# FFN bias of the last batch added by TensorE instead of GpSimd, with a new order of the last stage, in an adaLN transformer block

**Trace summary.** How to read it: one execution, slowest core, us unless ns; L and a number is a source line. 1 busy time by engine, 2 the same in 40 slices (tenths; PEclk the granted TensorE clock), 3 DMA queues, 4 the chain that set the end, 5 groups by cost and what they waited for, 6 DMA issues and landing times.

```text
span 1025.9 us, 13520 instructions
## 1 busy us (share of the span) xinstructions
PE 993.4 (97%) x4556; PEld 798.8 (78%) x4556; DVE 784.4 (76%) x1531; ACT 590.7 (58%) x972; POOL 465.0 (45%) x439
## 2 busy tenths in 40 slices
PE   6999999999999999999999999999999999999987
PEld 2567887888888888888888888888887787777775
DVE  5678759776859778685967778696776878789787
ACT  3334567655566466556646566574655766855832
POOL 0001322734518082552808254270825455576776
PEclk9999999999999999999999999999999999999999
DMA  8738555515134352533434252353423124443211
GB/s 301 283 123 289 205 205 196 195 42 195 66 128 146 123 185 94 178 140 128 142 121 165 88 193 66 132 230 114 165 96 141 61 83 138 150 154 124 62 51 72
DMA packets 47348, 147.99 MB, mean 144 GB/s; under 512 B 4632, under 2 KB 4632, under 8 KB 37552
## 3 DMA queue, kind: packets, MB, share of 16 engines
q1 hardware_dynamic: 47280, 147.14, 40.0%
HBM read 90.46 MB, written 56.66 MB: 143 GB/s over the span
## 4 chain that ended last, share of the span: by engine, by line
PE 79%; DVE 9%; issue 4%; ACT 4%; POOL 2%; DMA 2%; SPq 0%; ACTq 0%; DVEq 0%; POOLq 0%
PE kvq_ps L377 42%; PE o_ps L377 24%; PE ta_ps L395 3%; PE ta_ps L377 3%; PE tx_ps L475 2%; PE o_ps L496 2%; DVE h L1478 1%; DVE hu_lo L1436 1%; DVE y L1505 1%; PE o_ps L465 1%; DVE amax L1485 1%; DMA wof<-wmod 1%; ACT xr L755 1%; ACT xr L752 1%; DMA xa<-x 1%
## 5 line engine op out<-in xcount | busy, mean ns | idle before, releaser
L377 PE MATMUL kvq_ps<-hu_hi,w_hi 128*128 128x512 f32 x512 | 202.7, 396 | 1.4 <-DVE ek L1378 1.0
L377 PE MATMUL kvq_ps<-hu_lo,w_hi 128*128 128x512 f32 x512 | 199.7, 390 | 0.0
L377 PE MATMUL kvq_ps<-hu_hi,w_lo 128*128 128x512 f32 x512 | 199.5, 390 | 0.0
L1133 POOL TENSOR_TENSOR g<-g,rows 128x512 f32<-128x512 f32 x52 | 73.0, 1411 | 252.9 <-ACT g L792 252.9
L377 PEld LDWEIGHTS kvq_ps<-hu_hi,w_hi 128*128 128x128 f32 x512 | 96.2, 188 | 21.4 <-DVE ek L1378 1.4
L1147 POOL TENSOR_TENSOR h<-h,rows 128x512 f32<-128x512 f32 x64 | 94.5, 1478 | 39.4 <-ACT h L801 39.4
L377 PEld LDWEIGHTS kvq_ps<-hu_lo,w_hi 128*128 128x128 f32 x512 | 96.1, 188 | 20.4
L377 PEld LDWEIGHTS kvq_ps<-hu_hi,w_lo 128*128 128x128 f32 x512 | 96.3, 188 | 19.1
L1151 POOL TENSOR_TENSOR h<-y,s 128x512 f32<-128x512 fp8e4 x64 | 82.7, 1293 | 62.6 <-DVE y L1505 62.6
L377 PE MATMUL o_ps<-wd_hi,xd_hi 128*128 128x512 f32 x256 | 103.0, 402 | 1.3 <-DVE xd_lo L1513 1.1
L1411 DVE SCALAR_TENSOR_TENSOR xr<-kvq_ps,b_all,xr 128x512 f32<-128x512 f32 x64 | 47.9, 749 | 71.7 <-ACT xr L757 71.4
(11 more groups left out here) (177 smaller groups left out, 2279.9 us busy)
## 6 DMA issues: line engine op xcount, KB each, us to landing
xa<-x SPq DMA_DIRECT2D x16, 1024.0 KB, 7.0
h_spill<-hu_hi SPq DMA_DIRECT2D x16, 1024.0 KB, 9.0
h_spill<-hu_lo SPq DMA_DIRECT2D x16, 1024.0 KB, 11.0
hq_hi<-h_spill SPq DMA_DIRECT2D x16, 1024.0 KB, 4.8
hq_lo<-h_spill SPq DMA_DIRECT2D x16, 1024.0 KB, 7.0
misc<-x SPq DMA_DIRECT2D x64, 256.0 KB, 2.6
out<-g SPq DMA_DIRECT2D x52, 256.0 KB, 2.0
rows<-mod_rows SPq DMA_DIRECT2D x16, 256.0 KB, 3.9
```

Source lines behind the costliest of these rows:

```text
L377: last = pe.matmul(psum, a, b, start=start and m == 0, stop=stop and m == len(parts) - 1)
L1133: nc.gpsimd.tensor_tensor(gt(b)[:, t, :], gt(b)[:, t, :], rows[:, GA, :], ALU.mult).then_inc(gg_ok, 1)
```

**Timings so far.**

- median of 3 runs: 1028.32 us (1026.95 to 1029.2)
- the profiled execution's own time, and its span: 1027.66 us, 1025.9 us
- TensorE matmuls (PE) busy: 993.4 us, 97%
- VectorE (DVE) busy: 784.4 us, 76%
- ScalarE (ACT) busy: 590.7 us, 58%
- GpSimd (POOL) busy: 465.0 us, 45%
- `add_bias` of chunks in `g`, L1160: 52 calls, 1392 ns each
- the chain that ended last: PE 79%, DVE 9%, issue 4%, ACT 4%, POOL 2%, DMA 2%

**Computes.**

```python
# x: 4 x 2048 x 512, all float32; every weight is 512 x 512
sa, ca, ga, sb, cb, gb = six rows of 512 per batch, from silu(c) @ wmod
h = layernorm(x) * (1 + ca) + sa
Q, K = elu(h @ Wq + bq) + 1, elu(h @ Wk + bk) + 1
value = h @ Wv + bv
KV, Ksum = sum over the sequence of K * value and of K
V = Q * KV / (Q * Ksum + 1e-6)
x = x + ga * gelu(V @ Wo + bo)
h = layernorm(x) * (1 + cb) + sb
# xq, xs: blocks of 32 on a 6-bit grid, and their scales; wq, ws the same of the weight
x = x + gb * ((xq * xs) @ (wq * ws).T + bias)
```

**Modification.** For the four chunks of the last batch (12 to 15) the bias row is written as a high and a low part into `brow`, a piece of the key weight's tile that is free by then, and one more matmul with the selection matrix `sel` ends each group of `ffn`. `add_bias` of these 16 groups goes away. The rows SB and GBB of the last batch are loaded at other places of the DMA queue. The written-out order of the last stage is new on ScalarE, GpSimd and VectorE, from chunk 10 on; TensorE's order stays as it was.

```diff
+        def bias_by_matmul(b):
+            return b // CB == NB - 1
+        brow = w_hi[:, K_, 0, :]
 ...
                 load_xb(b, 3)
+                if b == NCH - CB:
+                    load_row(NB - 1, SB)
                 load_xb(b + 1, 0)
 ...
+                if b == NCH - CB:
+                    load_row(NB - 1, GBB)
                 store(b - 1, 0)
 ...
-                if b == NCH - BLAG:
-                    load_row(NB - 1, SB)
-                    load_row(NB - 1, GBB)
 ...
-                product(o_ps[t % 2][:, :],
+                last = product(o_ps[t % 2][:, :],
                         [p for kb in range(KB) for p in split3(...)],
+                               stop=not bias_by_matmul(b))
+                if bias_by_matmul(b):
+                    if t == 0:
+                        pe.wait_ge(blo_ok, 1)
+                    last = pe.matmul(o_ps[t % 2][:, :], sel[:, :], brow, start=False, stop=True)
+                last.then_inc(f_done, 1)
 ...
+            def bias_high():                       # ScalarE
+                act.wait_ge(rows_ld[GBB], 16 * NB)
+                act.wait_ge(k_mm, KB * NCH)
+                nc.scalar.activation(brow, rows[:, GBB, :], ACT.Identity).then_inc(bhi_ok, 1)
 ...
+            def bias_low():                        # VectorE
+                dve.wait_ge(bhi_ok, 1)
+                nc.vector.tensor_tensor(brow[64:P], rows[64:P, GBB, :], brow[64:P].bitcast(f32), ALU.subtract).then_inc(blo_ok, 1)
 ...
                 dve.wait_ge(f_done, TT * b + t + 1)
-                dve.wait_ge(x2b_ok, TT * b + t + 1)
+                if not bias_by_matmul(b):
+                    dve.wait_ge(x2b_ok, TT * b + t + 1)
 ...
 # GpSimd's order, chunk 15 (its other chunks in the same way)
             gate(15, 1)
             dequant(14, 2)
+            gate(15, 2)
             rstd_b(15, 0)
-            add_bias(14, 1)
+            gate(15, 3)
             dequant(14, 3)
             scale_row(15, 0)
             rstd_b(15, 1)
             scale_row(15, 1)
-            gate(15, 2)
-            add_bias(14, 2)
-            gate(15, 3)
+            rstd_b(15, 2)
+            scale_row(15, 2)
+            rstd_b(15, 3)
+            scale_row(15, 3)
             dequant(15, 0)
-            scale_row(15, 2)
-            rstd_b(15, 2)
-            add_bias(14, 3)
             dequant(15, 1)
-            scale_row(15, 3)
-            rstd_b(15, 3)
             dequant(15, 2)
-            add_bias(15, 0)
-            add_bias(15, 1)
             dequant(15, 3)
-            add_bias(15, 2)
-            add_bias(15, 3)
 ...
 # VectorE's order, from chunk 14's first xd_low
             xd_low(14, 0)
+            x2_add(15, 2)
+            x2_add(15, 3)
             xd_low(14, 1)
             q_adaln(15, 0)
+            final(14, 0)
+            xd_low(14, 2)
             q_amax(15, 0)
-            final(14, 0)
 ...
```

More of the change, by code:

```diff
@@ L160, in adaln_block @@
             sem, ("q_mm", "qe_ok", "q_ok", "x_ok", "ln_ok", "dhi_ok", "tn_ok", "dlo_ok"))
-        wphi_ok, wplo_ok, c_mm, c_ok, chi_ok, clo_ok = map(
-            sem, ("wphi_ok", "wplo_ok", "c_mm", "c_ok", "chi_ok", "clo_ok"))
+        wphi_ok, wplo_ok, c_mm, c_ok, chi_ok, clo_ok, bhi_ok, blo_ok = map(
+            sem, ("wphi_ok", "wplo_ok", "c_mm", "c_ok", "chi_ok", "clo_ok", "bhi_ok", "blo_ok"))
         qn = [sem(f"qn{i}") for i in range(2)]
@@ L489, in ffn @@
                     pe.wait_ge(gelu_ok, TT * b + t + 3)
-                product(o_ps[t % 2][:, :],
-                        [p for kb in range(KB) for p in split3(xd_hi[:, t % 2, kb, :], xd_lo[:, t % 2, kb, :],
-                                                               wd_hi[:, kb, :], wd_lo[:, kb, :])]).then_inc(f_done, 1)
+                last = product(o_ps[t % 2][:, :],
+                               [p for kb in range(KB) for p in split3(xd_hi[:, t % 2, kb, :], xd_lo[:, t % 2, kb, :],
+                                                                      wd_hi[:, kb, :], wd_lo[:, kb, :])],
+                               stop=not bias_by_matmul(b))
[4 more added lines that the diff above has]
+                last.then_inc(f_done, 1)
             def mod_row(psum, wm):
@@ L1020, in _ @@
             gelu(12, 1)
+            gelu(12, 2)
             squares(12, 0)
-            gelu(12, 2)
+            gelu(12, 3)
             squares(12, 1)
-            gelu(12, 3)
             nc.scalar.preload_act_table_set(LN_EXP_SET)
             exp_q(13, 0)
+            squares(12, 2)
             xd_high(11, 0)
@@ L1033, in _ @@
             centre(12, 0)
-            squares(12, 2)
-            centre(12, 1)
+            bias_high()
             exp_q(13, 3)
@@ L1038, in _ @@
             delta_high(13, 2)
+            centre(12, 1)
+            squares(12, 3)
+            xd_high(11, 3)
             centre(12, 2)
-            xd_high(11, 3)
             delta_high(13, 3)
             centre(12, 3)
-            squares(12, 3)
             nc.scalar.preload_act_table_set(GELU_SET)
@@ L1048, in _ @@
             squares(13, 0)
+            gelu(13, 3)
             squares(13, 1)
-            gelu(13, 3)
-            squares(13, 2)
             nc.scalar.preload_act_table_set(LN_EXP_SET)
             exp_q(14, 0)
+            squares(13, 2)
             xd_high(12, 0)
@@ L1061, in _ @@
             squares(13, 3)
+            centre(13, 1)
+            xd_high(12, 2)
             exp_q(14, 3)
-            xd_high(12, 2)
             delta_high(14, 2)
-            centre(13, 1)
             xd_high(12, 3)
@@ L1074, in _ @@
             squares(14, 0)
+            squares(14, 1)
             gelu(14, 3)
-            squares(14, 1)
             nc.scalar.preload_act_table_set(LN_EXP_SET)
@@ L1087, in _ @@
             squares(14, 3)
+            centre(14, 1)
+            xd_high(13, 2)
             exp_q(15, 3)
-            xd_high(13, 2)
             delta_high(15, 2)
-            centre(14, 1)
             xd_high(13, 3)
@@ L1100, in _ @@
             squares(15, 0)
-            squares(15, 1)
             gelu(15, 3)
@@ L1104, in _ @@
             centre(15, 0)
+            squares(15, 1)
             xd_high(14, 1)
             centre(15, 1)
+            squares(15, 2)
+            squares(15, 3)
             xd_high(14, 2)
+            centre(15, 2)
             xd_high(14, 3)
-            centre(15, 2)
-            squares(15, 2)
             centre(15, 3)
-            squares(15, 3)
             xd_high(15, 0)
@@ L1226, in _ @@
             gate(10, 2)
+            gate(10, 3)
             dequant(10, 0)
-            gate(10, 3)
             add_bias(10, 0)
+            scale_row(10, 2)
             dequant(10, 1)
-            scale_row(10, 2)
             rstd_b(10, 2)
@@ L1242, in _ @@
             scale_row(11, 0)
-            rstd_b(11, 0)
             gate(11, 2)
             scale_row(11, 1)
+            rstd_b(11, 0)
+            gate(11, 3)
             rstd_b(11, 1)
-            gate(11, 3)
             rstd_b(11, 2)
+            scale_row(11, 2)
             dequant(11, 0)
             add_bias(11, 0)
-            scale_row(11, 2)
             scale_row(11, 3)
@@ L1259, in _ @@
             dequant(11, 3)
+            gate(12, 2)
             add_bias(11, 2)
-            gate(12, 2)
+            gate(12, 3)
             add_bias(11, 3)
-            gate(12, 3)
             rstd_b(12, 0)
             rstd_b(12, 1)
+            rstd_b(12, 2)
             scale_row(12, 0)
-            rstd_b(12, 2)
             scale_row(12, 1)
+            rstd_b(12, 3)
             scale_row(12, 2)
             scale_row(12, 3)
-            rstd_b(12, 3)
             dequant(12, 0)
-            add_bias(12, 0)
+            gate(13, 0)
             dequant(12, 1)
-            add_bias(12, 1)
-            gate(13, 0)
             gate(13, 1)
+            gate(13, 2)
             dequant(12, 2)
-            gate(13, 2)
+            rstd_b(13, 0)
             dequant(12, 3)
             gate(13, 3)
-            rstd_b(13, 0)
-            add_bias(12, 2)
             rstd_b(13, 1)
-            add_bias(12, 3)
             rstd_b(13, 2)
@@ L1292, in _ @@
             dequant(13, 0)
-            add_bias(13, 0)
             gate(14, 0)
             dequant(13, 1)
-            add_bias(13, 1)
+            gate(14, 1)
             dequant(13, 2)
-            gate(14, 1)
-            dequant(13, 3)
             gate(14, 2)
             rstd_b(14, 0)
+            rstd_b(14, 1)
+            dequant(13, 3)
             gate(14, 3)
-            rstd_b(14, 1)
-            add_bias(13, 2)
             rstd_b(14, 2)
-            add_bias(13, 3)
             scale_row(14, 0)
@@ L1312, in _ @@
             dequant(14, 0)
-            add_bias(14, 0)
             gate(15, 0)
@@ L1831, in _ @@
             h_low(15, 2)
+            x2_add(10, 1)
             h_low(15, 3)
-            x2_add(10, 1)
             q_adaln(10, 0)
@@ L1837, in _ @@
             q_recip(10, 0)
+            q_adaln(10, 1)
```

(203 more changed lines are left out.)

**Estimate beforehand.** TensorE, busy 97% of the span, was taken to bound the kernel. Recovering 7.8 us of waits less 3.7 us of matmuls gave 4.1 us off 1028.3: 1024.2 us, 8 times in 10 between 1019 and 1028.5 us.

**Effect.** Change in run time: -0.2%.

| | before | after |
|---|---|---|
| median of 17 runs each | 1028.55 us | 1026.33 us (1025.26 to 1027.87) |
| the profiled execution's own time, and its span | 1027.66 us, 1025.9 us | 1027.38 us, 1025.6 us |

The ratio of after to before is 0.998, with a 95% interval of 0.9973 to 0.9988: faster by 2.1 us, where 4.1 us were forecast. The profiled execution of the changed kernel is one of its longest. The two spans differ by only 0.3 us, so the traces are read for where time moved, and sums are taken from the medians and ratios.

A forecast was written before the change was run, and what follows sets the result against it.

The forecast's parts named there:

- keeps its operations: Last stage: the attention input's chain through queries, ScalarE and VectorE is unchanged, so its 5.4 us of waits shrink less.
- GpSimd's additions hold VectorE back: Last stage: VectorE is fed by GpSimd and slowed beside it; 16 additions of about 1.4 us, 22 us, go.
- chunk 15's chain would start sooner: Last stage: chunk 15's residual additions move ahead of chunk 14's quarters; gate to last transposes starts several us sooner.
- The matmuls are paid in full: Last stage on TensorE: 16 added selection matmuls at 0.23 us each cost 3.7 us.
- Half of 15.5 us recovered: TensorE's named waits from 780 us on, 9.0 + 5.4 + 1.1 us: about half won back, 7.8 us.
- The other side: VectorE's own list sets the waits, none shrinks, matmuls add 3.7 us: 1032.0 us; slower by over 0.2% had 0.14.

**Why the prediction was right in its direction and wrong in its size.**

The change made the kernel 2.1 us faster (ratio 0.998, 0.9973 to 0.9988); 4.1 us were forecast. The gain comes from the additions taken off GpSimd: that part alone, with the old orders, gained 3.7 us. The main cause of its being small in the whole is shown: the change also carries a new order of chunk 11, the last chunk that is not of the last batch, and that order costs about 3 us. With that order alone put on the old kernel, the time rose by 3.0 us (ratio 1.003, 1.0018 to 1.0041). With that order alone put back in the changed kernel, the time was 1022.70 us (ratio to before 0.9953, 0.994 to 0.9967), 2.8 us better than the whole change by the ratios.

- **The step that failed.** The forecast let the waits for the attention input shrink less than the others, because the chain behind that input "keeps its operations"; that they could grow had no place in its sum. The chain keeps its operations, but the lists were rearranged: the quantisation of chunk 11's first group was moved between two steps of chunk 12's attention input. GpSimd's dequantisation and bias addition of that group follow the quantisation, so they moved too. TensorE's wait ahead of chunk 12's attention grew from 1.9 to 3.9 us, and all its waits for the attention input from 5.4 to 6.9 us. The forecast told of the new order only in chunks 14 and 15, and gave the other pieces no price.
- **Why that wait grew.** Those two GpSimd operations and the row scalings ahead of and behind them now run without a gap beside VectorE's steps, and three of these took 1.78, 1.51 and 1.78 us instead of 0.68, 0.48 and 0.68 us. With the dequantisation and the addition made 32 columns wide and no order changed, the wait was 2.6 us. These two operations therefore explain 1.3 of the 2.0 us. Two steps of 1.78 us were left in that kernel, each beside a row scaling; whether they or the quantisation's own 0.69 us make up the remaining 0.7 us was not separated.
- **GpSimd's additions hold VectorE back: right.** With the additions of the last batch replaced by matmuls, the row loads moved and every order left as it was, the kernel took 1024.35 us (ratio 0.9964, 0.9952 to 0.9977), a gain of 3.7 us. That is near the forecast 4.1 us. The waits for the FFN input fell from 10.1 to 4.8 us there, and to 4.0 us in the whole change. The forecast looked for the gain there, and it came there. By the traces it came by the slowing: the 16 quantisations from 870 us on took 1177 ns each before and 839 ns there, while VectorE's waits for GpSimd's results did not fall (14.6 and 15.6 us). That chunk 15's chain would start sooner by the new order added little: the new order of the chunks other than 11 is worth 1.1 us by the point values, not resolved.
- **The matmuls are paid in full: wrong.** They were priced at 16 x 0.23 = 3.7 us. The forecast said that a matmul is paid wherever TensorE was not waiting, and then charged all 16. With the 16 matmuls left out of the changed kernel the time was 1024.73 us, 1.0 us less by the ratios. From the two intervals the price lies between nothing and about 2.4 us, an estimate, and not at 3.7 us. In the traces 2.1 to 3.0 us of the time set free came back as waits of TensorE, nearly all ended by VectorE as before. So a matmul ahead of such a wait partly fills it; by how much is not resolved.
- **Half of 15.5 us recovered: too much.** The forecast's three rows of waits (two for the FFN input, one for the attention input) fell from 15.5 to 10.9 us, so 4.6 us and not 7.8 us. This error and the one on the matmuls lean against each other: with chunk 11's order put back the gain was 4.8 us (ratio 0.9953), close to 4.1 us, and that closeness is in part luck.
- **The other side.** The forecast's rival was that VectorE's own list sets the waits, so that none shrinks and the matmuls are simply added, for 1032.0 us. That did not happen. But at one place, chunk 12's attention, the order of that list did set the wait, and it grew.

The parts add up within their intervals. Bias alone -3.7 us, new order of chunk 11 +3.0 us, new order of the rest -1.1 us (not resolved by itself): -1.8 us, against -2.1 us measured.

How much of the 3 us is clock can only be estimated. In the profiled execution of the changed kernel TensorE's clock fell to its lower level behind the longer wait and withheld 3.4 us. It withheld 1.7 us in the profiled executions of both the kernel with chunk 11's old order and the one that had its new order alone, behind waits of 1.9 and 3.9 us, and none in that of before. The wait itself accounts for 2.0 us. Every run's mean granted clock is on record: with chunk 11's new order alone it was 0.9963 over six runs, against 0.9974 over eleven runs of before, which is 1.1 us of full clock. In the five of 17 runs of the changed kernel with a mean clock of 0.998, the clock of all five runs with chunk 11's old order, the time was 1025.88 us on average (ratio 0.9974), still 2.2 us above that kernel by the ratios. So by estimate the wait is about 2 us of the 3, and the clock about 1 us.

**What to carry to other kernels.**

Where a diff moves the order of the work, read each engine's list for what now stands between two steps of the chain that a busy engine waits for, and who follows the moved step on the other engines; a moved step brings its followers along. Price an added operation by where it lands: on an engine that is 97% busy over the whole span, 16 matmuls of 3.7 us in all cost 1.0 us by the point values (not resolved from nothing), where some stood ahead of waits that another engine ends. Taking work off an engine that is 45% busy can pay when that work runs beside, and stretches, the engine that ends the waits: it gained 3.7 us here.

**What the runs showed of the hardware.**

In these traces VectorE's steps with two inputs in SBUF look as if they waited for a GpSimd operation that is already running, rather than sharing with it. In the changed kernel such a step (`hu_lo`) that started at 855.89 us, beside a row scaling on GpSimd that ran from 855.64 to 857.12 us, ended at 857.67 us: its usual 0.68 us fits behind the other's end but for some 0.1 us. The step that has one input in PSUM and one in SBUF (`q_of`, at 853.00 us) took its usual 0.74 us beside a running dequantisation. The Trainium skill, page "SBUF — State Buffer", section "Who interferes with whom", states this as a lock on a port pair that is held for a whole instruction, taken by VectorE's instructions with two SBUF inputs and by GpSimd. The traces of this case agree, with 1.78 us against 0.68 us and 0.74 us unchanged. A step with only one such input and a column of scalars (`minus_x`, at 854.46 us) was held too: it took 1.51 instead of 0.48 us beside an addition that ended at 855.68 us.

The clock of TensorE fell to 0.50 behind waits of 1.9 us in some profiled executions and stayed at 1.00 behind one of 1.9 us in another. The Trainium skill, page "TensorE: Matmul & The Clock Gate", section "What's actually happening", says of a kernel's start that the number of matmuls at the lower level varies from run to run of the same kernel. Here the mean granted clock of the 17 runs of the changed kernel varied from 0.995 to 0.998, which agrees; where in those runs it varied no trace shows. At the same place in the traces of seven kernels, 0, 1.7 or 3.4 us of full clock were withheld.
